# Weights laid out by contraction rows on the host, the turning block taken out, and the integers widened inside the first block

### What does this kernel compute?

```python
# first branch: masked product of two weights, then gelu
attn = einsum('ds,td->st', w1, w2) * sparse_mask
y = gelu(einsum('bds,st->bdt', x, attn) + b2)
# second branch: gated, with 4-bit integers held as int32, and low-rank terms
def qlinear(x, q, scale, A, Bm):                 # q (out, in)
    w = (q.astype(float32) - 7.5) * (scale * 0.005)[:, None]
    return einsum('bsh,oh->bso', x, w) + 0.02 * (x @ A @ Bm)
g, u = qlinear(x, gate_q, ...), qlinear(x, up_q, ...)     # gate_q, up_q (1376, 512)
y = qlinear(silu(g) * u, down_q, ...)                     # down_q (512, 1376)
# third branch: attention, 32 query heads and 8 key heads of 16, with wq, wk, wv, and wo at its end
# fourth branch: eight low-rank experts (A, B of rank 16) weighted by softmax(x @ Wr.T + br)
```

### What was edited?

All weights are turned, and scales and factors arranged, by numpy before the launch (`turned_weights`), so that each loads with its contraction index on the partitions. The block `weights` and its transposes are gone, as are the turns of w2 in the first block and of wo and the experts' weights in the output block. What is left of the dequantising is in the first block, which is unrolled: ACT widens gate_q and up_q to f16 less 7.5 in eight pieces of 128x1376 between tiles, DVE dequantises down_q in eleven pieces of 128x512 and scales the scales, and POOL cuts the low-rank factors B in four steps. The first block has four y buffers in place of two, and takes the statistics of the first four tiles ahead of the masked product. Eleven products `down_A^T x down_B` of rank 32 are made at the start of the gated block and added to down's weights by DVE. wqkv is loaded during the gated block.

```diff
...
+UPQ_AT, DOWNQ_AT, GATEQ_AT = REG, REG + SLOT, REG + 2 * SLOT
+WD_AT, HT_AT, WQKV_AT = DOWNQ_AT, UPQ_AT, GATEQ_AT
+WU_AT = GATEQ_AT + 3 * DC * D
+WG_AT = WU_AT + DC * INNER // 2
+ATTN0_AT = WG_AT + DC * INNER // 2
+GATE_LOW_AT = ATTN0_AT + DC * D
+UP_LOW_AT = GATE_LOW_AT + INNER
+BOTH_A_AT = UP_LOW_AT + INNER
+WORK = BOTH_A_AT + DC * 2 * RANK
+GATED_WORDS = 12800
+DAT_AT = WORK + GATED_WORDS
+DB_AT = DAT_AT + INNER
...
+def load_gated_weights(sp, m, dram, GB, UB, down_scale):
+    for k in range(PARTS):
+        sp.dma_start(GB[k * RANK:(k + 1) * RANK, :], dram["gate_B"]).then_inc(m.low_in, 16)
+        sp.dma_start(UB[k * RANK:(k + 1) * RANK, :], dram["up_B"]).then_inc(m.low_in, 16)
+    sp.dma_start(m.f32(DB_AT, D)[0:RANK, :], dram["down_B"]).then_inc(m.low_in, 16)
+    sp.dma_start(m.f32(DAT_AT, INNER)[0:RANK, :], dram["down_AT"]).then_inc(m.low_in, 16)
+    sp.dma_start(m.f32(BOTH_A_AT, DC * 2 * RANK), dram["both_A"]).then_inc(m.low_in, 16)
+    sp.dma_start(m.scales, dram["scales"]).then_inc(m.low_in, 16)
+    sp.dma_start(down_scale, dram["down_scale"].unsqueeze(0).to_broadcast([P, D])).then_inc(m.low_in, 16)
...
-            sp.dma_start(W2.rearrange(kq, c=DC), dram["w2"].rearrange("(c p) d -> p c d", p=P)).then_inc(weights_in[0], 16)
-            sp.dma_start(cst, dram["consts"][:, 0:6 * P]).then_inc(consts_in, 16)
-            sp.dma_start(W1.rearrange(kq, c=DC), dram["w1"].rearrange("(c p) d -> p c d", p=P)).then_inc(weights_in[1], 16)
+            for c in range(DC):
+                sp.dma_start(W1[:, c * D:(c + 1) * D], dram["w1"][c * P:(c + 1) * P, :]).then_inc(w_in[c], 16)
+                sp.dma_start(W2T[:, c * D:(c + 1) * D], dram["w2T"][c * P:(c + 1) * P, :]).then_inc(w_in[c], 16)
+                if c == 0:
+                    sp.dma_start(cst, dram["consts"][:, 0:6 * P]).then_inc(consts_in, 16)
...
+            load_gated_weights(sp, m, dram, GB, UB, down_scale)
+            sp.dma_start(up_q, dram["up_qT"]).then_inc(m.up_in, 16)
+            sp.dma_start(m.i32(DOWNQ_AT, IT * D), dram["down_qT"]).then_inc(m.down_in, 16)
             sp.wait_ge(attn0_ready, DC)
+            sp.dma_start(gate_q, dram["gate_qT"]).then_inc(m.gate_in, 16)
...
+            def cut_factor(B, rest, at, step):
+                first, second = low_factors(m, at)
+                if step == 0:
+                    alone(pool.tensor_copy(second, B))
+                    alone(pool.tensor_copy(first[one, :], B[one, :]))
+                elif step == 1:
+                    alone(pool.tensor_tensor(out=rest, in0=B, in1=second, op=ALU.subtract))
+                elif step == 2:
+                    alone(pool.tensor_copy(first[two, :], rest[two, :]))
+                    alone(pool.tensor_copy(first[three, :], rest[three, :]))
+                elif step == 3:
+                    alone(pool.tensor_copy(second[two, :], rest[two, :]))
+                    alone(pool.tensor_tensor(out=first[three, :], in0=rest[three, :], in1=first[three, :], op=ALU.subtract))
+            for u in range(TILES // 2):
                 for p in range(2):
                     pool.wait_ge(stats_ready, u * 2 + p + 1)
                     branch_rstd(pool, m, pool_seq, p).then_inc(branch_rstd_ready, 1)
-            pool_seq.leave(TILES // 2)
+                if u == 2:
+                    pool.wait_ge(m.low_in, 16 * LOW_LOADS)
+                if 2 <= u < 6:
+                    pool.wait_ge(branch_rstd_ready, u * 2 + 2)
+                    cut_factor(GB, gate_rest, GATE_LOW_AT, u - 2)
+                    cut_factor(UB, up_rest, UP_LOW_AT, u - 2)
...
-            pe.wait_ge(weights_in[0], 16)
-            pe.wait_ge(consts_ready, 2)
             for dc in range(DC):
-                for tc in range(DC):
-                    last = pe.transpose(m.banks[dc][:, tc * P:(tc + 1) * P], W2[:, tc * D + dc * P:tc * D + (dc + 1) * P], m.ident)
-                last.then_inc(w2_turned, 1)
-            pe.wait_ge(weights_in[1], 16)
-            for sc in range(DC):
-                for dc in range(DC):
-                    if sc == 0:
-                        pe.wait_ge(w2T_ready, dc + 1)
+                pe.wait_ge(w_in[dc], 32)
+                for sc in range(DC):
                     last = pe.matmul(m.banks[4 + sc][:, :], W1[:, dc * D + sc * P:dc * D + (sc + 1) * P],
                                      W2T[:, dc * D:(dc + 1) * D], start=dc == 0, stop=dc == DC - 1)
-                last.then_inc(raw_ready, 1)
+                    if dc == DC - 1:
+                        last.then_inc(raw_ready, 1)
...
+                act.activation(y[k % Y], m.banks[2 + p][:, :], ACT.Gelu).then_inc(gelu_ready, 1)
+            def widen(W, q, ready, c):
+                if c == 0:
+                    act.wait_ge(ready, 16)
+                act.activation(W[:, c * INNER:(c + 1) * INNER], q[:, c * INNER:(c + 1) * INNER], ACT.Copy, bias=-Q_ZERO)
...
+            for u in range(TILES // 2):
+                if u == 1:
+                    act.wait_ge(rstd_ready, 2)
+                if u < TILES // 2 - 1:
+                    for p in range(2):
+                        normed(u * 2 + (2 + p), p)
                 for p in range(2):
                     gelu(u * 2 + p, p)
-                for p in range(2):
-                    keep(u * 2 + (2 + p), p)
-            pair(0)
-            act.wait_ge(rstd_ready, 2)
-            with act.Fori(1, TILES // 2 - 1) as u:
-                pair(u)
-            for p in range(2):
-                gelu(TILES - 2 + p, p)
+                if u < TILES // 2 - 1:
+                    for p in range(2):
+                        keep(u * 2 + (2 + p), p)
+                if 2 <= u < 4:
+                    for c in range(2 * (u - 2), 2 * (u - 1)):
+                        widen(WU, up_q, m.up_in, c)
+                if 4 <= u:
+                    widen(WG, gate_q, m.gate_in, u - 4)
+                if u == 4:
+                    act.wait_ge(m.low_in, 16 * LOW_LOADS)
+                    act.activation(m.f32(DB_AT, D)[0:RANK, :], m.f32(DB_AT, D)[0:RANK, :], ACT.Copy, scale=LR_SCALE)
...
+            dve.sem_inc(added, Y)
+            def x_statistics(c):
+                dve.wait_ge(x_in[c], 16)
+                for t in range(4 * c, 4 * c + 4):
+                    dve_seq.mark(dve.bn_stats(out=st16[:, 6 * t:6 * t + 6], in_=m.x(t)))
+                dve_seq.wait(dve)
+                for t in range(4 * c, 4 * c + 4):
+                    dve.bn_aggr(out=m.mv_next[:, 2 * t:2 * t + 2], in_=st16[:, 6 * t:6 * t + 6]).then_inc(x_stats, 1)
+            def widen_down(i):
+                if i == 0:
+                    dve.wait_ge(m.down_in, 16)
+                at = DOWNQ_AT + i * D
+                dve.scalar_tensor_tensor(out=m.f32(at, D), in0=m.i32(at, D), scalar=-Q_ZERO, in1=down_scale,
+                                         op0=ALU.add, op1=ALU.mult)
+            x_statistics(0)
...
+            for c in range(1, 4):
+                x_statistics(c)
+            for u in range(TILES // 2):
                 for p in range(2):
                     dve.wait_ge(gelu_ready, u * 2 + (p + 3))
-                    branch_stats(dve, m, dve_seq, p, y[p]).then_inc(stats_ready, 1)
+                    branch_stats(dve, m, dve_seq, p, y[(u * 2 + p) % Y]).then_inc(stats_ready, 1)
+                if u == 2:
+                    dve.wait_ge(m.low_in, 16 * LOW_LOADS)
+                    dve.tensor_scalar(out=m.scales, in0=m.scales, scalar1=Q_STEP, scalar2=None, op0=ALU.mult)
+                    dve.tensor_scalar(out=down_scale, in0=down_scale, scalar1=Q_STEP, scalar2=None, op0=ALU.mult).then_inc(scaled, 1)
+                if u == 3:
+                    dve.wait_ge(scaled, 1)
+                if 3 <= u < 7:
+                    for i in range(3 * (u - 3), min(3 * (u - 2), IT)):
+                        widen_down(i)
                 for p in range(2):
                     dve.wait_ge(branch_rstd_ready, u * 2 + p + 1)
-                    branch_add(dve, m, dve_seq, p, y[p], u * 2 + p).then_inc(added, 1)
+                    branch_add(dve, m, dve_seq, p, y[(u * 2 + p) % Y], u * 2 + p).then_inc(added, 1)
-            dve_seq.leave(TILES // 2)
...
-def weights(nc, m, s, dram):
...
+    product_made, wd_ready = s("b_product_made"), s("b_wd_ready")
+    product_bank = [m.banks[i] for i in (6, 7, 1, 2, 3)]
...
+            def down_low(i):
+                if i >= len(product_bank):
+                    pe.wait_ge(wd_ready, i - len(product_bank) + 1)
+                r = rows(i)
+                pe.matmul(product_bank[i % len(product_bank)][0:r, :], m.f32(DAT_AT + i * P, P)[0:RANK, 0:r], m.f32(DB_AT, D)[0:RANK, :],
+                          start=True, stop=True).then_inc(product_made, 1)
+            for i in range(IT):
+                down_low(i)
             for t in range(G):
                 turn(0, t)
             low_t(0)
+            pe.wait_ge(wd_ready, IT)
...
+            for i in range(IT):
+                r = rows(i)
```

(137 more changed lines are left out.)

255 lines of the change are left out of this document (17 added, 238 removed), and 5 rows, old and new, of the table _NAMES.

### What does the profiler show before the change?

One profiled execution on the slowest core, in us unless ns is written; L12 is line 12 of the kernel. 1 busy time (PEld: TensorE's weight loads), 2 busy tenths in 40 slices (PEclk: granted clock), 3 DMA queues, 4 the chain that ended last, 5 costly groups with the idle time before them and its releaser, 6 DMA issues. The chain is left out here.

```text
span 1635.9 us, 36841 instructions
## 1 busy us (share of the span) xinstructions
PE 1401.3 (86%) x10713; PEld 748.6 (46%) x10809; DVE 1087.5 (66%) x3636; ACT 827.3 (51%) x1562; POOL 404.0 (25%) x1251
## 2 busy tenths in 40 slices
PE   6968699999999799489989898998989899977766
PEld 3434344444444355245545454554545455443344
DVE  4786454554544359778878787887878788814556
ACT  2423441423313057357767676776767677740043
POOL 2240000000000124233433343343333344301121
PEclk9985699999999999779989999998999899998988
DMA  9400000000000025621101111110111110011111
GB/s 363 114 0 1 0 1 1 0 0 0 0 0 1 3 72 168 180 84 36 36 7 33 38 36 37 36 36 7 36 34 36 37 36 12 8 46 38 26 39 64
DMA packets 77977, 69.62 MB, mean 43 GB/s; under 512 B 44438, under 2 KB 62870, under 8 KB 77788
## 3 DMA queue, kind: packets, MB, share of 16 engines
q1 hardware_dynamic: 77788, 67.32, 13.1%
HBM read 36.90 MB, written 19.92 MB: 35 GB/s over the span
## 5 line engine op out<-in xcount | busy, mean ns | idle before, releaser
L1481 DVE TENSOR_REDUCE arena<-bank 128x32 f32<-128x512 f32 (+3 forms) x768 | 396.0, 549 | 119.6 <-PE bank L1328 58.0
L1419 ACT ACTIVATE arena<-bank 128x512 f32<-128x512 f32 x576 | 335.7, 610 | 178.3 <-PE bank L1339 103.7
L1325 PE MATMUL bank<-arena 96*128 96x512 bf16 (+3 forms) x768 | 248.8, 348 | 27.1 <-issue 19.9
L1339 PE MATMUL bank<-arena 123*128 123x512 bf16 x576 | 225.4, 396 | 10.7 <-ACT arena L1419 7.2
L1358 PE MATMUL bank<-arena 128*32 128x128 f32 x4608 | 171.7, 277 | 12.6 <-ACT arena L1419 12.4
L754 PE MATMUL bank<-arena 128*128 128x512 f16 (+1 forms) x704 | 168.2, 382 | 0.0
L199 POOL TENSOR_TENSOR arena<-arena 128x1 f32<-128x1 f32 x64 | 12.3, 192 | 586.7 <-DVE arena L195 586.2
L1577 POOL TENSOR_SCALAR arena<-arena 128x128 bf16<-128x128 bf16 x384 | 144.2, 376 | 43.3 <-DVE arena L1527 19.1
L763 PE MATMUL bank<-arena 128*128 128x512 f32 (+1 forms) x352 | 152.7, 593 | 1.6 <-DVE arena L876 1.6
L815 ACT ACTIVATE arena<-bank 128x512 f32<-128x512 f32 (+1 forms) x88 | 52.5, 597 | 174.0 <-PE bank L751 173.9
L1358 PEld LDWEIGHTS bank<-arena 128*32 128x32 f32 x4608 | 120.1, 110 | 43.0 <-ACT arena L1419 24.7
(11 more groups left out here) (217 smaller groups left out, 2298.8 us busy)
## 6 DMA issues: line engine op xcount, KB each, us to landing
arena<-qk_rows SPq DMA_DIRECT2D x16, 960.0 KB, 4.9
qk_rows<-arena SPq DMA_DIRECT2D x16, 768.0 KB, 4.1
arena<-arena SPq DMA_DIRECT2D x32, 256.0 KB, 2.8
arena<-in_x SPq DMA_DIRECT2D x4, 1024.0 KB, 12.4
out<-arena SPq DMA_DIRECT2D x16, 256.0 KB, 2.0
qk_rows<-arena SPq DMA_DIRECT2D x16, 192.0 KB, 4.7
arena<-in_down_q SPq DMA_DIRECT2D x1, 2752.0 KB, 16.6
arena<-in_up_q SPq DMA_DIRECT2D x1, 2560.0 KB, 18.7
```

The source lines that it names most:

```text
L1325: last = pe.matmul(bank[:, 0:k1 - k0], query_aug[st.slot][0:ROWS, h * P:(h + 1) * P], key_aug[st.p][0:ROWS, k0:k1], start=True, stop=not d ...
L1339: last = pe.matmul(bank[:, :], key_aug[st.p][0:KROWS, j * P:(j + 1) * P], query_aug[st.slot][0:KROWS, f * N:(f + 1) * N], start=True, stop ...
L1419: act.activation(probs[u % PROBS], back_bank[u % 2][:, :], ACT.Exp, scale=float(HD) ** -0.5).then_inc(probs_ready, 1)
L1481: dve.tensor_reduce(out=cm[:, h * 64 + k0 // CHUNK:h * 64 + k1 // CHUNK], in_=score_bank[bank_of_score(front, number)][:, 0:k1 - k0].rearr ...
```

### How long did it take before?

| | |
|---|---|
| median of 3 executions | 1639.01 us (1636.85 to 1640.96) |
| profiled execution | 1637.74 us, span 1635.9 us |
| PE busy | 1401.3 us (86%) |
| DVE busy | 1087.5 us (66%) |
| ACT busy | 827.3 us (51%) |
| POOL busy | 404.0 us (25%) |
| mean granted clock of PE | 0.93 |
| HBM read, written | 36.90 MB, 19.92 MB |

### What was predicted before the run?

A serial sequence of blocks sets the end, so any shrinking block shortens the span. From the profiled 1637.7 us: -59.5 - 3 + 3 - 3, about 1575 us; predicted 1574 us, 1562 to 1586.

### Did it help?

The edit saved 3.3% of the run time.

After the change the kernel takes 1584.79 us (median of 4 executions, 1583.52 to 1586.17), before it 1637.93 us (median of 4 in the same comparison). The ratio is 0.9673 (95% interval 0.9655 to 0.9691): 53 us less. The profiled execution of after has a span of 1584.4 us.

A forecast was written before the change was run, and what follows sets the result against it.

The forecast's parts named there:

- The turning block, -59.5 us: Block between the first layer and the gated one, no loads left to wait for: it vanishes, -59.5 us.
- The first block, forecast -3 us: First block: added ACT, DVE and POOL work partly hidden, DVE's loop begins sooner; net -3 us.
- DVE's added work: First block: eleven dequantisations at about 0.7 us add some 9 us with scale products; slack hides only a part.
- POOL's cutting of the low-rank factors: First block: POOL's cutting of the factors may delay a reciprocal root or two; no size given.
- DVE's loop: First block: masked product no longer waits for turned w2, so the loop on DVE begins about 5 us earlier.
- wait on itself for much of its slack: First block: DVE, busy 55.7 of 77.3 us, waits on itself for much of the rest.
- ACT's eight widenings, forecast free: First block: eight 128x1376 widenings fit on ACT, which is busy 28.5 of 77.3 us.
- The gated start, forecast +3 us: Start of the gated block: eleven products ahead of the turns, 10 to 20 us of PE, mostly given back; net +3 us.
- PE would be warmed by them: Gated block's start, 21.5 us at clock 0.58: with PE warmed by the products it gives most of their time back.
- The output block, forecast -3 us: Output block: 4.7 us of turns go; the gathering is also waited for, so -3 us.
- the forecast's bad case: First block stretched by over 65 us by unrolled code and DVE-POOL interference, to about 1645 us; slower given 0.02.

### Why was the prediction right, and which of its terms were wrong?

The forecast was 1574 us, 1562 to 1586, faster with 0.97; measured were 1584.8 us. Direction and range held, the likeliest value was 10.8 us too low. That the range held is in part luck: attention and experts, which the forecast took as unchanged, together came out 4.8 us shorter, and without that the time would have been about 1589.6 us, just past the range. The main cause of the gain is the block that vanished: 59.5 us of turning weights, between two barriers, with nothing loading meanwhile. The first block and the gated block's start gave 13.5 us of it back.

- **The turning block, -59.5 us: right.** Blocks follow one another here, and its window is simply gone; in the profile after, the gated block starts where the first one ends.
- **The first block, forecast -3 us, measured +1.0.** The step that failed was the one that counted DVE's added work as the cost, and let POOL's cutting of the low-rank factors at most delay a reciprocal root or two. The early part was better than thought: DVE's loop starts 10.6 us sooner, where 5 had been expected. But while POOL casts or subtracts 1376 columns, nine of DVE's instructions were held up by about 1 to 2.6 us each, 15.3 us in all. With the cut left out the block ended at 97.7 us in place of 112.3, and three groups of DVE instructions fell from 37.4 to 22.1 us of busy time; the loop to the block's end then took 68.0 us, less than the 71.0 before the change, with DVE's dequantising in it. With the dequantising left out and the cut kept, the block ended at 101.7 us; what it costs without the cut no run shows. The forecast also had DVE wait on itself for much of its slack; in the trace before the largest of its waits is 9.2 us for ACT, and those on itself are 2.9 us. With the casts on ACT and the subtractions on DVE it ended at 103.3 us, all work done. The page "SBUF — State Buffer" of the Trainium skill, section "Who interferes with whom", says as much: a GpSimd instruction that reads SBUF and a DVE instruction with two SBUF inputs, or in a 2-port mode, exclude one another for a whole instruction. The trace agrees: an operation of 0.15 us lasted 2.77 us beside one of POOL's subtractions.
- **ACT's eight widenings, forecast free: right.** They took 10.6 us of ACT (1.36 us each), nothing waited for them, and PE kept its pace of 8.65 us a pair of tiles until DVE held it up.
- **The gated start, forecast +3 us, measured +12.5.** The eleven small products ahead of the turns were priced at 10 to 20 us, and took 19.11 (eleven times the 2.07 us read from the trace would be 22.8, so the upper bound was a little low). About 5 us of it was to hide behind the statistics, and did: without the products the first turn comes 5.3 us after the block's start. What failed was the next step, that PE would be warmed by them and most of the time come back. The granted clock stayed at 0.50 through all eleven and the turns behind them, and nothing came back: from the first turn to the first gated product it is 14.6 us with the products and 14.5 without. Padded with zero rows from 32 to 128 the same passes took 12.06 us, clock 0.80, that stretch 11.1 us, and the kernel 1576.6 us. The page "TensorE: Matmul & The Clock Gate" of the Trainium skill, section "What's actually happening", has the gate open by how busy PE has been; read as time without a gap, 19 us should have opened it. Here 32-row passes did not and 128-row passes did, so the measurement decides. Without the products the kernel took 1571.1 us, and with eight of them made while PE idled at the end of the first block 1571.7 us: it was their place in the queue, ahead of the turns, that cost.
- **The output block, forecast -3 us, measured -0.3.** What failed was to count most of the 4.7 us of turns as waited for. They had been hidden behind the gathering of the first tiles: without them PE only stood idle until the first tile was there, and then ran its first products at a lower clock, 9.07 us in place of 7.03. With the turns put back the block took 103.1 us against 103.9.
- **What was not in the sum: attention -9.8 us, experts +5.0.** Neither block's work was changed. In the kernel before, PE stalled six times, 7.9 us in all, at one line of attention's loop, with nothing to wait for that the profile knows; with 16 useless transposes ahead, that kernel took 1630.7 us in place of 1637.7, and attention 754.4 in place of 764.1. So the 9.8 us in attention do not come from what the change set out to do, but most likely from where the code came to stand; that moved code is the cause, and not the shift in time that came with it, was not shown apart. That padded kernel has attention (754.4 us) and experts (82.6 us) as long as the kernel after has them, and against it the change is worth about 46 us (1630.7 less 1584.8), the sum of the other blocks' differences (46.7). Why the experts' block takes 77.6 us in one kernel and 82.6 in the next stays open.

The blocks' misses, against the forecast's own sum of 1575.2 us and the profiled execution of 1586.2: 4.0 (first block) + 9.5 (gated start) + 2.7 (output) - 4.8 (attention and experts) - 0.4 (the rest) = 11.0 us. In the forecast's bad case, a first block longer by 65 us, its own terms give 1643 us and not 1645; it did not come near.

### What carries over to other kernels?

Work that is moved out of a block is free only on an engine and in a place where nobody queues behind it: ask of each piece which engine idles, for how long, and what stands behind it. Here PE idled for 22 us right before it was given 19 us of products, and moving them by one barrier was worth 13 us. Long POOL instructions on SBUF beside a chain of DVE were paid here in DVE's own busy time, not as waits; compare the mean of a group with the same group in another profile. Before a difference of less than 1% is put down to a change, look whether untouched blocks moved as well.

### What did the runs show of the hardware that had not been expected?

- Useless instructions can make a kernel faster: 16, 32 or 48 more transposes ahead of attention took 10 us off it (764.1 to 754.4 us). Of these, 7.9 us are one stall of PE, 1.3 us on average in six halves of the loop, that none of the thirteen other kernels has.
- PE busy without a gap for 19.11 us on 32 rows stayed at 1.2 GHz, after idle times of 22.3, 11.4, 13.8 and 8.0 us alike; on 128 rows the clock rose within the 12.06 us.
- At the high clock six such 32-row products took 5.41 us, right behind dense work: they did not lose the clock at once. Eight in a row took 9.12 us there, the clock 0.77 on average and 0.50 in the last 3.5 us.
- Beside POOL's subtractions of 1376 columns a DVE operation on one column took 2.77 us in place of 0.15, all of it busy time, while the statistics of the summed tiles took 694 ns on average with POOL's cut and without it.
